# Two-layer attention and mixture-of-experts kernel: routing by marks and keys, first layer's shared output projection moved behind its experts

### Which function is being tuned?

```python
# layer 0: 64 experts of width 64, 4 choices a token, at most 64 tokens an expert
scores = softmax(flat @ Wr + router_bias)
topk_scores, topk_idx = top_k(scores, 4)
topk_scores = topk_scores / topk_scores.sum(-1, keepdims=True)
eid, w, tok = topk_idx.reshape(-1), topk_scores.reshape(-1), repeat(arange(N), 4)
pos = (cumsum(one_hot(eid, 64)) * one_hot(eid, 64)).sum(-1) - 1
valid = pos < 64
xb = zeros((64, 64, 256)).at[eid, pos].set(flat[tok], mode='drop')
yb = (silu(xb @ Wg) * (xb @ Wu)) @ Wd
out = zeros((N, 256)).at[tok].add(yb[eid, minimum(pos, 63)] * (w * valid)[:, None])
out = out + (silu(flat @ Sg) * (flat @ Su)) @ Sd      # shared expert, width 512
# layer 1: 32 experts of width 96, 4 choices a token, no limit on the tokens of an expert,
# shared expert of width 512 times sigmoid(x @ shared_expert_gate_w.T)
```

### What was edited?

- VectorE no longer finds indices. It replaces the four largest logits of each token by a mark (`match_replace`) and compares, which gives the 0/1 choices. Each choice gets a key, from which the slot follows; `max` of the keys yields four slots per token. The weights are picked by comparing keys, in four small instructions in each of the first eight expert steps.
- The one-hots of slots are compared in 16 bits against patterns that GpSimd writes once near the start, laid out with the 32 choices innermost, so TensorE reads them with a stride.
- Counting and `rows_of_slots` stand earlier in TensorE's order, and layer 0's GpSimd makes three instead of five of the shared hidden products.
- Layer 0's `shared_out` stands behind the experts, its addition to the stream too. The order of the SyncE queue stays as it was: shared output done, `shared_w` of the next layer, results. The results of tiles 0 to 3 go to another buffer.

```diff
-EARLY_H = 5, 1
+EARLY_H = 3, 1
...
+KEY = 8192.0
+KEY_STRIDE = 2 * CAP
+REPLACED = 2.0
...
+        iota_pk = sb("iota_pk", [P, P, KT], BF16)
+        iota_jk = sb("iota_jk", [P, BLOCKS, KT], BF16)
...
+        def out_bank(moe, q):
+            return bank[4 + (q + 2) % 4 if moe is moe0 else 4 + q]
...
+            pool.wait_ge(conv_done, IC)
+            nc.gpsimd.iota(iota_jk[:], pattern=[[1, BLOCKS], [0, KT]], base=0, channel_multiplier=0,
+                           allow_small_or_imprecise_dtypes=True).then_inc(consts_set, 1)
+            for half in range(2):
+                nc.gpsimd.iota(iota_pk[:, half * CAP:(half + 1) * CAP, :], pattern=[[1, CAP], [0, KT]],
+                               base=half * KEY_STRIDE, channel_multiplier=0,
+                               allow_small_or_imprecise_dtypes=True).then_inc(consts_set, 1)
...
-                    if (k, w) == ((3, 0) if moe is moe0 else (1, 1)):
+                    if (k, w) == ((1, 1) if moe is moe0 else (1, 0)):
                         count(moe)
-                    if moe is moe0 and (k, w) == (2 * SC - 1, 0):
+                    if moe is moe0 and (k, w) == (4, 0):
...
+                    if a == TILES // 2 and moe is moe0:
+                        pe.wait_ge(moe.y_copied, moe.steps)
                     for j in range(SC):
-                        ins = mm(bank[4 + a // 2][:, a % 2 * D:(a % 2 + 1) * D], hshT[:, j, a * P:(a + 1) * P],
+                        ins = mm(out_bank(moe, a // 2)[:, a % 2 * D:(a % 2 + 1) * D], hshT[:, j, a * P:(a + 1) * P],
...
-                    ins = mm(bank[3][:, 0:2 * n], place_hot[:, c, :], block_rows[:, c, :, 0:n],
+                    ins = mm(bank[3][:, 0:2 * n], place_hot[:, :, c], block_rows[:, :, 0:n, c],
...
-                            pe.wait_ge(moe.sh_y_added, 4)
+                            pe.wait_ge(moe.sh_silu_done, 2 * SC)
...
-                shared_out(moe)
                 if moe is moe1:
+                    shared_out(moe)
                     rows_of_slots(moe)
                     pe.wait_ge(moe.scattered, 16 * (KT - LATE_SCATTERS))
                     pe.wait_ge(moe.sh_y_added, 4)
                     keep_warm(bank[7], WARM["layer 1's tokens"])
                 experts(moe)
+                if moe is moe0:
+                    shared_out(moe)
...
-                steps.wait(v.tensor_reduce(tmax[:], lg, AX, ALU.max))
-                steps.wait(v.tensor_tensor(lg, lg, tmax[:].unsqueeze(2).broadcast_to([P, TILES, E]), ALU.subtract))
-                steps.wait(v.tensor_scalar(lg, lg, UNDERFLOW, None, ALU.max))
                 for a in range(TILES):
                     steps.mark(v.max(top_v[:, a, :], lg[:, a, :]))
                 steps.settle()
+                steps.mark(v.tensor_tensor(lg, lg, top_v[:, :, 0:1].broadcast_to([P, TILES, E]), ALU.subtract))
+                steps.mark(v.tensor_tensor(best[:, :, 0:TOPK], top_v[:, :, 0:TOPK],
+                                           top_v[:, :, 0:1].broadcast_to([P, TILES, TOPK]), ALU.subtract))
+                steps.settle()
+                v.tensor_scalar(lg, lg, UNDERFLOW, None, ALU.max).then_inc(moe.key_ready, 1)
+                v.tensor_scalar(best[:, :, 0:TOPK], best[:, :, 0:TOPK], UNDERFLOW, None, ALU.max
+                                ).then_inc(moe.key_ready, 1)
+                dve.wait_ge(moe.key_ready, 2)
                 for a in range(TILES):
-                    ins = v.max_index(top_i[:, a, :], top_v[:, a, :], lg[:, a, :])
-                    steps.mark(ins)
+                    steps.mark(v.match_replace(mk[:, a, :], best[:, a, :], lg[:, a, :], REPLACED))
                 steps.settle()
-                v.tensor_copy(idxf[:], top_i[:, :, 0:TOPK].rearrange("p a k -> p k a")).then_inc(moe.key_ready, 1)
-                dve.wait_ge(moe.key_ready, 1)
+                picks = chosen[:, 0:TILES * E].rearrange("p (a e) -> p a e", e=E)
+                v.tensor_scalar(picks, mk, 1.0, None, ALU.is_gt).then_inc(moe.chosen_ready, 1)
+                dve.wait_ge(moe.chosen_ready, 1)
                 dve.wait_ge(consts_set, CONSTS)
-                steps.wait(v.tensor_tensor(hot.rearrange("p (a e) -> p a e", e=E),
-                                           iota_e[:, 0:E].unsqueeze(1).broadcast_to([P, KT, E]),
-                                           idxf[:].rearrange("p k a -> p (k a)").unsqueeze(2).broadcast_to([P, KT, E]),
-                                           ALU.is_equal))
-                with nc.allow_low_precision(reason="sums of zeros and a one are exact"):
-                    v.tensor_reduce(chosen[:, 0:TILES * E], hot.rearrange("p (k m) -> p m k", k=TOPK), AX,
-                                    ALU.add).then_inc(moe.chosen_ready, 1)
-                dve.wait_ge(moe.cum_done, 1)
-                cm = cum[:].rearrange("p a e -> p (a e)")[:, 0:TILES * E]
+                ahead = bank[1][:, 0:TILES * E].rearrange("p (a e) -> p a e", e=E)
                 if moe is moe0:
-                    steps.wait(v.tensor_copy(cm, bank[1][:, 0:TILES * E]))
+                    own = based.rearrange("p (a e) -> p a e", e=E)
+                    steps.wait(v.tensor_tensor(own, key_base[:].unsqueeze(1).broadcast_to([P, TILES, E]), picks, ALU.mult))
+                    dve.wait_ge(moe.cum_done, 1)
+                    steps.wait(v.scalar_tensor_tensor(ky, ahead, float(1 - KEY_STRIDE), own, ALU.max, ALU.add))
                 else:
-                    steps.wait(v.tensor_copy(counts[:], bank[2][:, 0:E]))
+                    dve.wait_ge(moe.cum_done, 1)
+                    steps.wait(v.tensor_scalar(counts[:], bank[2][:, 0:E], -1.0, None, ALU.mult))
                     steps.wait(v.tensor_tensor(above[:], counts[:].unsqueeze(2).broadcast_to([P, E, LEVELS]),
                                                iota_blk[:].unsqueeze(1).broadcast_to([P, E, LEVELS]), ALU.is_gt))
                     steps.mark(v.memset(ones_row[:], 1.0))
                     steps.wait(v.tensor_reduce(nblk[:], above[:], AX, ALU.add))
                     steps.wait(v.tensor_tensor_scan(blk_end[:], ones_row[:], nblk[:], 0.0, ALU.mult, ALU.add))
-                    steps.wait(v.tensor_tensor(first_slot[:], blk_end[:], nblk[:], ALU.subtract))
-                    steps.wait(v.tensor_scalar(first_slot[:], first_slot[:], float(BLOCK), None, ALU.mult))
-                    steps.wait(v.tensor_tensor(cm.rearrange("p (a e) -> p a e", e=E),
-                                               bank[1][:, 0:TILES * E].rearrange("p (a e) -> p a e", e=E),
-                                               first_slot[:].unsqueeze(1).broadcast_to([P, TILES, E]), ALU.add))
-                def place(first, last):
-                    r, q = slice(first * TILES, last * TILES), slice(first * TILES * E, last * TILES * E)
-                    steps.wait(v.tensor_tensor(prd[:, q].rearrange("p (k m) -> p k m", k=last - first),
-                                               hot[:, q].rearrange("p (k m) -> p k m", k=last - first),
-                                               cm.unsqueeze(1).broadcast_to([P, last - first, TILES * E]), ALU.mult))
-                    steps.wait(v.tensor_reduce(pos[:, r], prd[:, q].rearrange("p (a e) -> p a e", e=E), AX, ALU.add))
-                    if moe is moe1:
-                        v.tensor_copy(slot_i[:, r], pos[:, r]).then_inc(moe.slots_ready, 1)
-                fidx = idxf[:].rearrange("p k a -> p (k a)")
+                    steps.wait(v.tensor_tensor(first_slot[:], nblk[:], blk_end[:], ALU.subtract))
+                    steps.wait(v.tensor_scalar(first_slot[:], first_slot[:], float(BLOCK), KEY, ALU.mult, ALU.add))
+                    steps.wait(v.tensor_tensor(mk, ahead, first_slot[:].unsqueeze(1).broadcast_to([P, TILES, E]), ALU.add))
+                    steps.wait(v.tensor_tensor(ky, mk, picks, ALU.mult))
+                for a in range(TILES):
+                    steps.mark(v.max(top_k[:, a, :], ky[:, a, :]))
+                steps.settle()
+                v.tensor_scalar(slot_i[:].rearrange("p (k a) -> p k a", k=TOPK),
+                                top_k[:, :, 0:TOPK].rearrange("p a k -> p k a"), -1.0, KEY, ALU.mult, ALU.add
+                                ).then_inc(moe.slots_ready, 1)
+                dve.wait_ge(moe.slots_ready, 1)
...
-                steps.mark(v.tensor_scalar(part_i[:, 0, :], slot_i[:], 7, None, ALU.logical_shift_right))
-                steps.wait(v.tensor_scalar(part_i[:, 1, :], slot_i[:], P - 1, None, ALU.bitwise_and))
-                steps.wait(v.tensor_copy(part_f[:], part_i[:]))
-                dve.wait_ge(table_set, 1 if moe is moe0 else 2)
-                steps.mark(v.tensor_tensor(block_hot[:, :, 0:B],
-                                           bank[TABLE_BANK][:, P:P + B].unsqueeze(1).broadcast_to([P, KT, B]),
-                                           part_f[:, 0, :].unsqueeze(2).broadcast_to([P, KT, B]), ALU.is_equal))
```

(128 more changed lines are left out.)

29 lines of the change are left out of this document (10 added, 19 removed).

### What does the profiler show before the change?

How to read it: one execution, slowest core, us unless ns; L and a number is a source line. 1 busy time by engine, 2 the same in 40 slices (tenths; PEclk the granted TensorE clock), 3 DMA queues, 4 the chain that set the end, 5 groups by cost and what they waited for, 6 DMA issues and landing times.

```text
span 650.5 us, 10230 instructions
## 1 busy us (share of the span) xinstructions
PE 538.8 (83%) x3352; PEld 402.5 (62%) x3352; DVE 397.6 (61%) x947; ACT 356.3 (55%) x849; POOL 325.0 (50%) x256
## 2 busy tenths in 40 slices
PE   7999998999999999977899976505889939999700
PEld 5965776777777777756447865305844837777400
DVE  4842246788788879999983423328786813555433
ACT  5756688999899988996323321004323205666402
POOL 1000002577787778984416777723017742666603
PEclk9999899999999999998999997856889979999955
DMA  8878800032132123210652694169207276551172
GB/s 302 282 254 288 301 0 2 1 123 73 65 111 83 64 71 124 88 42 0 223 230 74 205 395 166 70 199 367 105 6 197 89 204 190 165 153 68 36 254 69
DMA packets 53245, 93.33 MB, mean 143 GB/s; under 512 B 5553, under 2 KB 41801, under 8 KB 52945
## 3 DMA queue, kind: packets, MB, share of 16 engines
q1 hardware_dynamic: 44112, 75.05, 34.3%
q0 software_dynamic: 6912, 15.61, 7.1%
q10 hardware_dynamic: 2176, 2.10, 1.0%
HBM read 68.62 MB, written 27.39 MB: 148 GB/s over the span
## 4 chain that ended last, share of the span: by engine, by line


## 5 line engine op out<-in xcount | busy, mean ns | idle before, releaser
L625 POOL DMA_INDIRECT results_dram<-yb,row_put x80 | 80.2, 1003 | 51.8 <-issue 35.0
L584 POOL TENSOR_TENSOR y_ssm<-y_ssm,weighted 128x1024 f32<-128x1024 f32 x32 | 75.9, 2375 | 42.6 <-DVE weighted L1500 42.4
L1494 DVE TENSOR_TENSOR_SCAN bank<-bank,drive 128x512 f32<-128x512 f32 x64 | 78.5, 1227 | 2.0 <-POOL drive L565 0.3
L565 POOL TENSOR_TENSOR drive<-du_sb,b_bc 128x1024 f32<-128x1024 f32 x32 | 75.8, 2370 | 2.4 <-DMA c_bc<-bc_dram 2.4
L1130 ACT ACTIVATE probs<-probs,negmax 128x256 f32<-128x256 f32 x128 | 63.3, 501 | 8.0 <-DVE negmax L1473 7.9
L796 PE MATMUL bank<-vo_w,attT 128*128 128x256 f32 x256 | 61.4, 383 | 2.0 <-ACT attT L1130 1.4
L1130 ACT ACTIVATE xbT<-bank 128x512 f32<-128x512 f32 x40 | 23.8, 596 | 71.2 <-PE bank L959 71.1
L844 PE MATMUL bank<-probsT,ctxN_cur 128*128 128x512 f32 x128 | 60.6, 595 | 1.3 <-ACT probsT L1130 1.3
L788 PE MATMUL bank<-ctxT,qT 128*128 128x256 f32 (+1 forms) x256 | 61.6, 384 | 0.0
L782 PE MATMUL bank<-xnT,qk_w 128*128 128x256 f32 (+1 forms) x256 | 60.5, 379 | 0.0
L782 PEld LDWEIGHTS bank<-xnT,qk_w 128*128 128x128 f32 x256 | 48.6, 190 | 19.0 <-issue 13.9
(11 more groups left out here) (193 smaller groups left out, 1089.7 us busy)
## 6 DMA issues: line engine op xcount, KB each, us to landing
ew<-in_experts_w SPq DMA_DIRECT2D x16, 768.0 KB, 8.4
b_bc<-bc_dram SPq DMA_DIRECT2D x16, 512.0 KB, 3.6
c_bc<-bc_dram SPq DMA_DIRECT2D x16, 512.0 KB, 4.8
slots_dram<-zeros SPq DMA_DIRECT2D x3, 2048.0 KB, 15.8
ew<-in_experts_gu SPq DMA_DIRECT2D x1, 6144.0 KB, 25.0
fold_w<-in_fold_w SPq DMA_DIRECT2D x8, 640.0 KB, 6.0
results_dram<-zeros SPq DMA_DIRECT2D x2, 2048.0 KB, 15.8
hshT<-results_dram SPq DMA_DIRECT2D x8, 512.0 KB, 5.6
```

Source lines behind the costliest of these rows:

```text
L565: nc.gpsimd.tensor_tensor(drive[:, c, :], du_sb[:, c, :], b_bc[:, BC_BUF[j], :], ALU.mult).then_inc(drive_set, 1)
L584: nc.gpsimd.tensor_tensor(y_ssm[:, c, :], y_ssm[:, c, :], weighted[:, c, :], ALU.add).then_inc(y_added, 1)
L625: nc.gpsimd.indirect_dma_start(out=moe.results, out_offset=bass.IndirectOffsetOnAxis(ap=row_put[:, 2 * s + u:2 * s + u + 1], axis=0), in_= ...
L1494: v.tensor_tensor_scan(bank[STATE_BANK][:], bank[DECAY_BANK[h]][:], drive[:, c, r], 0.0, ALU.mult, ALU.add).then_inc(scan_done, 1)
```

### What were the times without the change?

| | before |
|---|---|
| device time, median of 3 runs | 653.11 us (652.59 to 653.43) |
| time of the profiled execution | 652.22 us |
| span of the profiled execution | 650.5 us |
| TensorE matmul busy | 538.8 us (83%) |
| VectorE busy | 397.6 us (61%) |
| ScalarE busy | 356.3 us (55%) |
| GpSimd busy | 325.0 us (50%) |
| mean granted TensorE clock | 0.925 |

### Did it help?

About level: a run takes 0.45% less time than it did.

The changed kernel takes 651.02 us (median of 20 runs, 648.01 to 653.86), the kernel before 654.27 us (median of 20); the ratio is 0.9955 with a 95% interval of 0.9939 to 0.9972, some 3 us less. The forecast was 645.5 us in a range of 639 to 650.5 us, a gain of 7.6 us from the 653.11 us that the first three runs of the kernel before had given. The profiled execution took 651.34 us, its span is 649.6 us, its mean granted TensorE clock 0.924.

A forecast was written before the change was run, and what follows sets the result against it. The prediction took GpSimd's issue of indirect DMAs to bound the kernel around both mixtures. Some 4.5 to 5 us left of 12 us in layer 0 and 2.7 us in layer 1 summed to 7.5 us less: 645.5 us, range 639 to 650.5 us.

The forecast's parts named there:

- this price: Layer 0's SyncE queue: waits for the shared projection, then loads 1.5 MB of weights before results; of 12 us 4.5 to 5 left.
- That GpSimd bounds layer 0: Layer 0's experts: GpSimd issues 64 indirect DMAs without a gap, 344.04 to 428.20 us, about 1.3 us each.
- the projection in front of the experts was off its path: Layer 0, kernel before: the shared expert's 13.98 us output projection on TensorE is off the path; moving it alone wins nothing.
- Row numbers 12 us earlier: Layer 0's routing: a shorter VectorE chain and the moved matmuls give GpSimd its row numbers 12 us earlier.
- The large comparison in 16 bits: Layer 0's routing on VectorE: the 4.41 us comparison should about halve in 16 bits.
- GpSimd's last scatter near 416 us and TensorE's last expert matmuls near 404.5 us: End of layer 0's experts: the scatter ends near 416 us; the matmuls, before at 416.5 us, near 404.5 us.
- The projection at full clock: Layer 0, behind the experts: 14 us on TensorE plus some 2 us after idle gaps, ending near 420.5 us.
- The rival, in which it takes 28 us at half clock: Layer 0's moved projection: half clock delays results to about 437 us, 658 us in all; slower by over 0.2%: chance 0.08.
- Results loading at 425 us instead of 429.5 us, of 12 us some 4.5 to 5 left: Layer 0's SyncE queue: results load after the projection and about 4.4 us of weights, keeping 4.5 to 5 us.
- Layer 1: 2.7 us forecast: Layer 1's routing: slots are ready about 2.7 us earlier, and GpSimd's 32 scatters with them.
- counts in full: Layer 1: GpSimd's 32 scatters are issued back to back, so the 2.7 us earlier slots are gained in full.
- The sum: Whole kernel: layer 0's and layer 1's gains together give 7.5 us less, for 645.5 us.

### Why was the prediction wrong: the way was right, the gain was mis-sized?

**The main cause.** The changed kernel is about 3 us faster, because the earlier row numbers bring GpSimd's chain of indirect DMAs forward, and no more, because the SyncE queue's order gives most of it back: it waits for the shared projection, then moves 1.5 MB of the next layer's weights, and only then the results. With the results' loads put ahead of both, and nothing else changed, the kernel took 643.61 us instead of 651.02 us (ratio to the kernel before 0.9868 instead of 0.9955, which are 5.7 us). The prediction had seen this price and put it at some 7 us. What it had too large is what the price is taken from: it counted 12 us in layer 0 and 2.7 us in layer 1, 14.7 us, and without the price the change was worth 1.3%, about 8.6 us.

**That GpSimd bounds layer 0, and that the projection in front of the experts was off its path, was right** for the kernel before: GpSimd issued 64 indirect DMAs from 344.04 to 428.20 us with 0.30 us between them, while the projection ran from 345.43 to 359.41 us, and no result was waited for. But the prediction did not say how the two parts hang together. With only the routing changed the kernel took 653.0 us (ratio 1.0006, 0.9979 to 1.0033): GpSimd started at 335.4 us and then waited 7.15 us and 3.08 us for TensorE's experts, which stood behind the projection. With only the projection moved it took 658.52 us (ratio 1.0084, 1.0048 to 1.0119). The two effects alone add up to a loss of about 6 us; together they gain 3 us. So the move is what lets GpSimd use the earlier row numbers.

**Row numbers 12 us earlier: too much by 1.6 us.** Counted from the logits, the first gather came 10.4 us earlier. The large comparison in 16 bits was to halve from 4.41 us and took 3.35 us, the product behind it took 1.75 us instead of 1.21 us, both beside multiplications of GpSimd (more on that below), and the 32 matmuls that read with a stride took 4.08 us where the dense ones had taken 1.09 us.

**GpSimd's last scatter near 416 us and TensorE's last expert matmuls near 404.5 us: this step failed.** The prediction moved both by the full 12 us of the row numbers, as if GpSimd alone still set the pace. They ended at 422.7 us and 411.3 us. Of the 7 us on TensorE, 2 were there before the routing (the logits came at 314.24 us instead of 312.29 us), 1.6 come from the row numbers, and 3.04 us from a wait of GpSimd for the first result, which the prediction put at nothing. TensorE's first expert matmuls came only 4.9 us earlier (355.68 instead of 360.62 us), although the 14 us of the projection were gone from their front. The trace shows two losses in between, each about as long as the wait. The first is TensorE's clock in the shared expert's hidden products. Here are 32 of these matmuls in the kernel before, then in the changed kernel:

```profile
326.68 13.98 PE L918 MATMUL bank<-xnT,shared_w 128*128 128x512 f32 x32
...
333.73 16.59 PE L929 MATMUL bank<-xnT,shared_w 128*128 128x512 f32 x32
```

The granted clock was 1.00 from 320 to 345 us before; in the changed kernel it was 0.50 from 333 to 339 us, and it had begun to fall while TensorE ran the 32 matmuls on the one-hots. In the kernel with the results' loads first these products took 15.58 us, and GpSimd's wait was 2.32 us. The second loss is on ScalarE. TensorE ended the hidden products at 350.2 us, and ScalarE then still changed its tables twice before it copied the experts' first tokens, here in the changed kernel's timeline of ScalarE:

```profile
351.46 1.28 ACT L1147 ACT_TABLE_LOAD   x1
352.76 0.63 ACT L1147 ACTIVATE expl<-logits 128x512 f32<-128x512 f32 x1
353.30 0.24 ACT L1147 ACTIVATE top_e<-best 128x64 f32<-128x64 f32 x1
353.55 1.28 ACT L1147 ACT_TABLE_LOAD   x1
354.85 0.20 ACT L1147 ACTIVATE table_col<-eps_col 128x1 f32<-128x1 f32 x1
354.95 1.07 ACT L1147 ACTIVATE xbT<-bank 128x512 f32<-128x512 f32 x2
```

Before, these 3.5 us lay under the projection's 13.98 us; now TensorE stands idle for 4.48 us ahead of its first expert matmuls. With only the routing changed, where the projection covers them again, it stood idle there for 0.34 us. The Trainium skill's page "ScalarE: Activation LUTs", section "What ACT_TABLE_LOAD costs", gives about 1283 ns for one load; the 1.28 us of these rows agree. How much of GpSimd's wait is the tables and how much the clock is read from this order alone: neither was taken out by itself. With the one-hots stored as before, so that TensorE reads densely, the experts' first tokens were transposed from 349.7 us (350.2 us with the stride), the clock fell to 0.50 too, and GpSimd still waited 2.48 us: the stride is not the cause of that wait.

**The projection at full clock was right.** It was forecast at 14 us and some 2 us more for a slow start. It took 13.98 us, at a granted clock of 1.00 in 411 to 425 us, and none of the 2 us. The rival, in which it takes 28 us at half clock, did not occur.

**Results loading at 425 us instead of 429.5 us, of 12 us some 4.5 to 5 left: this term was mis-sized, as it rests on the step that failed.** With the expert matmuls ending at 411 us, the projection ended at 425.07 us, 4.6 us later than forecast, and the weights' transfer went ahead of the results: the first results were combined at 434.34 us, before at 434.54 us. Counted from the logits 2.2 us were left at this point. The order's own price had been seen, and its size was about right: with the projection alone moved, last scatter to first results took 12.8 us instead of 7.3 us, 5.5 us more. What was wrong is how early the two chains ahead of it end.

**Layer 1: 2.7 us forecast, 1.4 us measured at the first scatter, 0.5 us at the experts,** both counted from the logits' copy. In the profiled execution TensorE's count was waited for 2.06 us (1.36 us before), and a scan of 32 elements took 1.04 instead of 0.22 us. In three further kernels with the new routing (the results' loads first, the one-hots written with a stride, the one-hots stored as before) the first scatter came 2.6 us earlier than before, so the earlier slots were about right. That the scatters' gain "counts in full" is the second step that failed. The last scatter, the SyncE queue's second load of down weights and TensorE's first work on the experts, first in the kernel before, then in the changed one:

```profile
522.02 0.34 SPq L466 DMA_DIRECT2D down_w<-in_experts_d  x1
528.33 0.98 POOL L658 DMA_INDIRECT slots_dram<-xn,slot_i  x1 [0.30 <-issue]
536.12 1.94 PE L959 MATMUL bank<-ident,xb 128*128 128x128 f32 x8 [9.41 <-DMA xb<-slots_dram]
...
523.21 0.34 SPq L474 DMA_DIRECT2D down_w<-in_experts_d  x1
526.91 0.98 POOL L669 DMA_INDIRECT slots_dram<-xn,slot_i  x1 [0.30 <-issue]
535.96 1.94 PE L973 MATMUL bank<-ident,xb 128*128 128x128 f32 x8 [6.44 <-DMA xb<-slots_dram]
```

From the last scatter to the experts it is 7.8 us before and 9.1 us in the changed kernel. Between them lie the last scatters' landing and 8 loads of tokens, and the down weights move in the same stretch. Their load waits for layer 1's row numbers, which the strided matmuls delay (5.78 instead of 1.52 us). Over the seven kernels of this document the time from the last scatter to the experts was 9.1 to 9.5 us in the three where this load was issued 3.7 us ahead of the last scatter, 7.8 and 7.9 us in the two where it was 6.3 us, and 5.5 and 5.6 us in the two where it was about 10 us. So the down weights most likely delay the tokens; no run moved that load alone.

**The sum.** Forecast: 5 us and 2.7 us. Measured in the profiled executions, from the logits: 1.6 us up to layer 1's logits, 0.5 us up to its experts, and another 0.7 us behind them, 2.9 us in all. The two spans differ by 0.9 us only, as the changed kernel's layer 0 logits came 1.95 us later. The forecast also set out from 653.11 us, the median of three runs, where 20 runs give 654.27 us: a gain of 3.25 us from 653.11 us would have ended at 649.9 us, inside the range by luck of that start, and is less than half of the 7.6 us forecast. The range's upper end, 650.5 us, left 2.6 us of the gain; the order of the queue ties the results to the slower of two chains, which makes a larger loss no tail event.

**Left open.** In all five kernels with the new routing the logits of layer 0 came at 313.4 to 314.3 us, in the two with the old one at 312.3 and 312.9 us. GpSimd's new patterns are not it: the first of them starts behind a wait for a load of `ctx` that ends at 29.6 to 30.7 us in the five kernels and at 28.3 and 28.5 us in the two, so the delay is there already. Whether it is the new places of the buffers or the executions' spread wasn't tried; the profiled execution of the kernel before, at 652.22 us, was 2 us below its median. Nor is it settled whether the stride costs 2.4 us in all: with the one-hots stored as before the kernel took 649.7 us (ratio 0.9918, 0.9897 to 0.9939), an interval that touches the changed kernel's.

### What carries over to other kernels?

When a computation is moved behind a stage to clear its front, look at what the DMA queue waits for by that computation: the queue here issued its loads in the order of the program (weights at 425.10 us, results at 425.61 us), and a load that nobody needs soon must not stand ahead of one that the next stage waits for. Shortening a chain and moving the work in front of its consumer may each be worth nothing or less alone (here ratios of 1.0006 and 1.0084, together 0.9955); ask for each part what it would wait for without the other. When a chain that set the pace is shortened, ask how early the engines that feed it can be ready. And whatever ran hidden under the moved work, table changes here, comes to light.

### What did the runs show of the hardware?

**Two engines on one pair of ports.** The changed kernel's comparison of 4,096 16-bit elements, first in layer 0, where GpSimd multiplies out of SBUF at the same time, then in layer 1, where it issues DMAs only. The timelines of VectorE and GpSimd:

```profile
323.92 1.55 POOL L624 TENSOR_TENSOR hshT<-sh_silu,sh_up 128x512 f32<-128x512 f32 x1 [2.29 <-ACT sh_silu L1147]
324.26 3.35 DVE L1737 TENSOR_TENSOR place_hot<-iota_pk,part_f 128x4096 bf16<-128x4096 bf16 x1
...
506.51 2.29 DVE L1737 TENSOR_TENSOR place_hot<-iota_pk,part_f 128x4096 bf16<-128x4096 bf16 x1
```

GpSimd's multiplication ends at 325.47 us, and from there to its own end the comparison took 2.14 us, about what it takes undisturbed. So undisturbed the forecast's half of 4.41 us was right. In the old order of the one-hots it took 5.49 us (323.94 to 329.43 us) and 4.42 us undisturbed, and GpSimd's multiplication beside it, 1.27 us otherwise, took 4.05 us, until 1.1 us behind the comparison's end:

```profile
326.49 4.05 POOL L624 TENSOR_TENSOR hshT<-sh_silu,sh_up 128x512 f32<-128x512 f32 x1 [1.35 <-ACT sh_silu L1147]
```

The kernel before took the pattern from PSUM, and GpSimd's multiplication beside its comparison took 1.27 us (at 334.99 us). The Trainium skill's page "SBUF — State Buffer", section "SBUF: two separate sides", says that a VectorE instruction with two inputs in SBUF and a GpSimd instruction that reads SBUF exclude each other from a shared pair of ports, and that whichever starts first holds it for its whole instruction; these rows agree.

**Strides.** VectorE's comparison took 19.43 us instead of 3.35 us when it wrote 2-byte elements 256 bytes apart. TensorE's 32 matmuls over one-hots read 64 bytes apart took 5.78 us in layer 1, and 1.52 us when read densely (with the one-hots in the old order). The granted clock fell from 1.00 to 0.50 at 520 us in the middle of the strided ones, and their pace, 7 to 8 matmuls a us, stayed. The same page, in the section "Door 1: The DMA port swizzle", states that SBUF has 16-byte lines and that a stride is free up to 8 bf16 elements; here the strides are 128 and 32 elements, and the rows agree that they aren't free.
